# Projections in another order, and two square roots on another engine, in a fused attention and MLP kernel

**Profiler page.** One profiled execution on the slowest core, in us unless ns is written; L12 is line 12 of the kernel. 1 busy time (PEld: TensorE's weight loads), 2 busy tenths in 40 slices (PEclk: granted clock), 3 DMA queues, 4 the chain that ended last, 5 costly groups with the idle time before them and its releaser, 6 DMA issues.

```text
span 1761.1 us, 28293 instructions
## 1 busy us (share of the span) xinstructions
PE 1612.2 (92%) x10680; PEld 476.7 (27%) x10680; DVE 1313.5 (75%) x2618; ACT 987.9 (56%) x1173; POOL 718.7 (41%) x460
## 2 busy tenths in 40 slices
PE   7899999999999999995999499999999999999995
PEld 3232323333332323221444211111111111111122
DVE  5767666666757666742566599999999999999965
ACT  3444555445454545442555307777777777777774
POOL 3577887888787888886233100000000000000012
PEclk8999999999999999997999658999999999999998
DMA  5100000000000000000012520111111211111000
GB/s 114 34 11 13 14 12 9 13 13 8 20 7 14 14 14 13 14 13 17 18 37 59 155 43 10 30 28 30 40 24 24 42 24 24 25 24 24 1 2 24
DMA packets 76217, 46.42 MB, mean 26 GB/s; under 512 B 22158, under 2 KB 74930, under 8 KB 76082
## 3 DMA queue, kind: packets, MB, share of 16 engines
q1 hardware_dynamic: 74738, 43.38, 11.5%
q10 hardware_dynamic: 1344, 1.25, 0.2%
HBM read 25.66 MB, written 9.31 MB: 20 GB/s over the span
## 4 chain that ended last, share of the span: by engine, by line
PE 26%; DVE 18%; ACT 4%; DMA 2%; issue 2%; SPq 1%; POOL 0%; DVEq 0%; ACTq 0%; POOLq 0%
DVE maxpart L1908 16%; PE ps_o L1804 10%; PE ps_r L1766 6%; ACT probs L1725 3%; PE ps_h L1151 3%; PE ps_e L1794 2%; DMA qrows<-maxrow 2%; PE ps_h L1161 1%; PE ps_r L1783 1%; PE ps_g L1246 0%; SPq L1647 0%; DVE prod L1391 0%; PE ps_r L1849 0%; PE ps_u L1172 0%; PE ps_j L1197 0%
## 5 line engine op out<-in xcount | busy, mean ns | idle before, releaser
L1908 DVE TENSOR_REDUCE maxpart<-ps_r 128x1 f32<-128x512 f32 x1024 | 634.5, 682 | 25.6 <-PE ps_r L1766 24.0
L1725 ACT ACTIVATE probs<-ps_e 128x1024 f32<-128x1024 f32 x512 | 504.9, 1023 | 194.3 <-PE ps_e L1794 189.3
L369 POOL TENSOR_TENSOR acc<-acc,probs 128x1024 f32<-128x1024 f32 (+3 forms) x256 | 503.4, 1966 | 76.6 <-ACT probs L422 55.1
L422 ACT ACTIVATE probs<-ps_e 128x1024 f32<-128x1024 f32 (+1 forms) x320 | 285.9, 902 | 369.6 <-PE ps_e L591 123.7
L1766 PE MATMUL ps_r<-krows,qrows 60*128 60x512 bf16 x1024 | 347.1, 402 | 50.0 <-DVE maxpart L1908 17.9
L608 PE MATMUL ps_o<-probs,v 128*64 128x512 f32 (+3 forms) x1280 | 307.7, 560 | 0.2 <-ACT pv_raw L429 0.2
L1690 POOL TENSOR_TENSOR rstd<-veps,power 128x4 f32<-128x4 f32 x8 | 8.1, 1013 | 699.8 <-DVE veps L1958 699.8
L698 DVE TENSOR_REDUCE maxpart<-ps_x 128x2 f32<-128x1024 f32 x192 | 234.5, 1221 | 74.7 <-PE ps_x L516 74.7
L1794 PE MATMUL ps_e<-qrows,krows 62*128 62x512 bf16 x1024 | 279.0, 386 | 3.0 <-DMA qrows<-maxrow 1.3
L1804 PE MATMUL ps_o<-probs,v 128*9 128x512 f32 x2048 | 269.5, 599 | 12.4 <-ACT probs L1725 12.3
L1766 PEld LDWEIGHTS ps_r<-krows,qrows 60*128 60x128 bf16 x1024 | 79.9, 94 | 466.5 <-DVE maxpart L1908 348.3
(11 more groups left out here) (309 smaller groups left out, 1391.7 us busy)
## 6 DMA issues: line engine op xcount, KB each, us to landing
qrows<-q_rows SPq DMA_DIRECT2D x64, 192.0 KB
rbc<-rden SPq DMA_DIRECT2D x128, 64.0 KB, 2.1
q_rows<-parts_q SPq DMA_DIRECT2D x24, 128.0 KB, 2.4
k_rows<-parts_k SPq DMA_DIRECT2D x24, 128.0 KB, 2.4
krows<-k_rows SPq DMA_DIRECT2D x16, 192.0 KB, 5.0
w_rows<-parts_w SPq DMA_DIRECT2D x6, 256.0 KB, 2.3
qrows<-a_rows SPq DMA_DIRECT2D x64, 24.0 KB
qrows<-w_rows SPq DMA_DIRECT2D x64, 24.0 KB
```

Of the source, the lines that this page charges most:

```text
L369: pool.tensor_tensor(acc[:, u % 2, :, o:], acc[:, u % 2, :, o:], probs[:, turn % RING, :, o:], ALU.add)\
L422: act.activation(probs[:, turn % RING, :, o:], ps_e[:, turn % 2, :, o:], ACT.Exp, scale=1.0 / math.sqrt(D0))\
L1725: act.activation(probs[:, HG * (turn % 2) + hh], ps_e[:, e % 2], ACT.Exp).then_inc(s_ex, 1)
L1908: dve.reduce_max(maxpart[:, at:at + 1], ps_r[:, k, :], AX.X).then_inc(s_bf[k], 1)
```

**Starting point.**

| what | us |
|---|---|
| median of three runs | 1762.89 (1761.5 to 1762.89) |
| the profiled execution's own time | 1762.89 |
| its span | 1761.1 |
| TensorE busy, 866 to 900 us | 33.57 of 34.00 |
| VectorE busy, 866 to 900 us | 21.51 |
| ScalarE busy, 866 to 900 us | 19.77 |
| GpSimd busy, 866 to 900 us | 8.98 |
| granted TensorE clock, 866 to 972 us | 1.00 |
| ScalarE: gelu / the scaled copy behind it / eviction of q | 0.69 / 0.72 / 0.67 |
| ScalarE: square root of 128x4 | 0.21 |
| ScalarE: table load for the square root, at 827.8 and at 968.5 | 1.28 each |

**Computes.**

```python
def _L0_ffn_ref(x, w1_w, w1_s, w2_w, w2_s, h1_w, h1_s, h2_w, h2_s, w3_w, w3_s):
    h = jax.nn.silu(_tlin(x, w1_w, w1_s)) * _tlin(x, w2_w, w2_s)
    h = jax.nn.gelu(_tlin(h, h1_w, h1_s), approximate=False)
    h = jax.nn.gelu(_tlin(h, h2_w, h2_s), approximate=False)
    return _tlin(h, w3_w, w3_s)
...
    mixed_q = hidden_states @ wq + bq
    mixed_k = hidden_states @ wk + bk
    mixed_v = hidden_states @ wv + bv
    glo = jnp.mean(mixed_q, axis=1, keepdims=True)
    c = jnp.tanh(mixed_q @ wfq + bfq + (glo @ wfg + bfg))
```

**Patch.** It changes two things. In the chunks 1 to 3 the projections of the chunk before are put elsewhere in the lists: on TensorE q moves behind the first two products of the second hidden layer, f and v change places, and so do their uses of the bank `ps_j`; ScalarE and VectorE follow (q's eviction behind the first gelu, f's behind the last one, `value` directly behind `key` and ahead of the last `hidden_low`). And the two LayerNorms that took ScalarE's square root and VectorE's reciprocal take GpSimd's power of -0.5, as the others do.

```diff
--- before.py
+++ after.py
@@ -879,7 +879,6 @@
         mv = sb("mv", [P, 4, 2])
         veps = sb("veps", [P, 4])
         power = sb("power", [P, 4])
-        root = sb("root", [P, 4])
         rstd = sb("rstd", [P, 4])
         t1 = sb("t1", [P, 4])
         xn = sb("xn", [P, 4, P])
@@ -966,7 +965,7 @@
             T_USES += [("n1", c - 1)] * (c > 0) + [("n0", c + 1)] * (c + 1 < NQ)
         T_USES += [("n1", NQ - 1)]
         T_AT = {use: 2 * n for n, use in enumerate(T_USES)}
-        J_AT = {(kind, c): 4 * c + n for c in range(NQ) for n, kind in enumerate("qkfv")}
+        J_AT = {(kind, c): 4 * c + n for c in range(NQ) for n, kind in enumerate("qkvf")}
         J_AT.update({(kind, NQ - 1): 4 * (NQ - 1) + n for n, kind in enumerate("qfkv")})
         J_FREE = dict(J_AT)
         J_FREE.update({("k", NQ - 1): J_AT["q", NQ - 1] + 1, ("v", NQ - 1): J_AT["q", NQ - 1] + 2})
@@ -1084,6 +1083,7 @@
 
             pool.memset(power[:, :], -0.5).then_inc(s_pw, 1)
             pool.wait_ge(s_pw, 1)
+            inverse_root(0)
             features_low(0)
             for c in range(NQ):
                 for o in range(NH):
@@ -1095,6 +1095,7 @@
                     features_low(c + 1)
                 if c > 0:
                     query_parts(c - 1)
+            inverse_root(T_AT["n1", NQ - 1] // 2)
             query_parts(NQ - 1)
 
         @block.tensor
@@ -1214,19 +1215,18 @@
                 hidden(c, 0, (3,))
                 if c + 1 < NQ:
                     to_tokens("n0", c + 1)
+                hidden(c, 1, (0, 1))
                 if c > 0:
                     project("q", c - 1)
-                hidden(c, 1, (0, 1))
-                if c > 0:
                     project("k", c - 1)
                 hidden(c, 1, (2,))
                 if c + 1 < NQ:
                     to_features("n0", c + 1)
                 if c > 0:
-                    project("f", c - 1)
+                    project("v", c - 1)
                 hidden(c, 1, (3,))
                 if c > 0:
-                    project("v", c - 1)
+                    project("f", c - 1)
             last_layer(NQ - 1)
             c = NQ - 1
             to_tokens("n1", c)
@@ -1251,10 +1251,6 @@
 
         @block.scalar
         def _(act):
-            def square_root(n):
-                act.wait_ge(s_ve, n + 1)
-                act.activation(root[:, :], veps[:, :], ACT.Sqrt).then_inc(s_rt, 1)
-
             def features_out(norm, c):
                 act.wait_ge(s_tp, T_AT[norm, c] + 2)
                 if norm == "n0":
@@ -1300,7 +1296,6 @@
                 else:
                     act.activation(cgate[:, CHUNK[c]], j_bank(kind, c)[:, :], ACT.Copy).then_inc(s_jf, 1)
 
-            square_root(0)
             features_out("n0", 0)
             for c in range(NQ):
                 for o in range(NH):
@@ -1310,20 +1305,19 @@
                 if c > 0:
                     features_out("n1", c - 1)
                 gelu(c, 0, NH - 1)
+                gelu(c, 1, 0)
                 if c > 0:
                     projected("q", c - 1)
-                gelu(c, 1, 0)
                 gelu(c, 1, 1)
                 if c > 0:
                     projected("k", c - 1)
                 gelu(c, 1, 2)
                 if c + 1 < NQ:
                     features_out("n0", c + 1)
+                gelu(c, 1, 3)
                 if c > 0:
                     projected("f", c - 1)
-                gelu(c, 1, 3)
             c = NQ - 1
-            square_root(T_AT["n1", c] // 2)
             features_out("n1", c)
             projected("q", c)
             act.wait_ge(s_fb, 1)
@@ -1368,8 +1362,6 @@
                 dve.tensor_scalar(veps[:, :], mv[:, :, 1], EPS, None, ALU.add).then_inc(s_ve, 1)
                 dve.wait_ge(s_rt, n // 2 + 1)
                 dve.wait_ge(s_ve, n // 2 + 1)
-                if (name, c) in (("n0", 0), ("n1", NQ - 1)):
-                    link(dve.reciprocal(rstd[:, :], root[:, :]))
                 link(dve.tensor_tensor(t1[:, :], rstd[:, :], rstd[:, :], ALU.mult))
                 link(dve.tensor_tensor(t1[:, :], t1[:, :], veps[:, :], ALU.mult))
                 link(dve.tensor_scalar(t1[:, :], t1[:, :], -0.5, 1.5, ALU.mult, ALU.add))
@@ -1475,9 +1467,8 @@
                 hidden_low(c, 1, 2)
                 if c > 0:
                     key(c - 1)
+                    value(c - 1)
                 hidden_low(c, 1, 3)
-                if c > 0:
-                    value(c - 1)
             c = NQ - 1
             residual(c)
             norm("n1", c)
```

**Effect.** Run time went up by 1.0%.

| what | before | after |
|---|---|---|
| median, us | 1762.89 (1761.5 to 1763.77) | 1779.34 (1779.0 to 1783.94) |
| ratio to the kernel before | | 1.0102 (1.0088 to 1.0117) |
| the profiled execution's own time, us | 1762.89 | 1781.96 |
| its span, us | 1761.1 | 1780.2 |
| start of the second attention's first `maxpart`, us | 1011.86 | 1032.28 |

The kernel became slower. The two medians stand 16.5 us apart; by the ratio, which rests on all executions of both kernels, it is 18.0 us (0.0102 x 1762.89), that is 1780.9 us. The last two lines of the table place it: it arises ahead of the second attention (20.4 us in this one execution); behind that the changed kernel took 1.3 us less.

What follows compares the result with a forecast made beforehand. The prediction took TensorE to bound the stage from 866 to 972 us. Its terms, 4.2 + 4.2 + 2.9 for the chunk ends and 1.3 for the roots, gave +12.6 us: 1775.5 us, range 1768.5 to 1779.5.

Steps and rivals of the forecast that it cites:

- The main cause: Before f at a chunk end: f waits for value() behind key() and ends near 904.8 instead of 900.54, +4.2 us.
- The step that failed: Behind f at two chunk ends: the last layer's product and next chunk's gates follow, with nothing added to the +4.2 us.
- k's wait for q: At k's projection through ps_j: k needs q's eviction (0.67 by the table), so TensorE stands 0.7 us.
- The third chunk end: At the third chunk end: key() ends near 969.8, f near 971.6, the residual moves from 971.3 to 974.2, +2.9 us.
- the other two ends: At two chunk ends: f ends later by 4.2 us each, TensorE's stand for q's eviction included.
- The roots: At two LayerNorms: GpSimd's power with hand-over 1.12 us against 0.49, +1.3 us together; dropped table loads give nothing back.

**Why the prediction was wrong.**

The direction and the places were right, the size was not: 12.6 us were forecast, and 18.0 us came by the ratio (1780.9 us), above the upper end of the range, 1779.5 us. In single executions it is seen best in the stage alone, from its first product to the first `maxpart` of the second attention:

| kernel | stage in the profiled execution, us | more than before |
|---|---|---|
| before | 184.02 | |
| the two roots moved, nothing else | 185.08 | 1.06 |
| changed | 204.88 | 20.86 |
| changed, a second trace | 208.02 | 24.00 |
| changed, v read ahead of `key` | 190.72 | 6.70 |
| changed, 17 unused products in the place of each wait before f | 200.57 | 16.55 |
| changed, q at its old place | 199.16 | 15.14 |
| changed, the 17 unused products and q at its old place | 196.12 | 12.10 |

**The main cause, forecast and confirmed.** The f projection became the last of a chunk's four projections through one PSUM bank, and waits until VectorE has read the v projection from it. VectorE does that behind the four steps of `key`. The trace has TensorE standing there three times, 10.3 us in all. With the read of v put ahead of `key`, and everything else as changed, that wait is gone and the kernel takes 1767.56 us against 1761.79, ratio 1.0032 (1.0020 to 1.0044), where the whole change measured 1.0102 (1.0088 to 1.0117).

**The step that failed: the work behind the wait was priced at the durations of a TensorE that had not stood.** The forecast's sum took f's end plus an unchanged rest (the last layer's product and the next chunk's gates) for each chunk, and so put the clock at nothing. But behind a wait of 3.6 us the granted clock often falls to the lower level (0.59 on average over 907.3 to 912.1 us), and the same instructions, f to the second gate product, take 7.72 us instead of 4.85. In the changed kernel's trace this adds 2.87 us at the first chunk end, nothing at the second, and at the third 1.68 us (the eight products of the last layer start 3.41 us before the next ones, 1.73 us before the change): 4.5 us. In the second trace of the same kernel all three ends are hit, and the same count gives 7.4 us. Seventeen useless products in the place of each wait (the filler) show that it is the standing that costs this: the granted clock then stays at 1.00 at all three ends, and the stage takes 4.3 and 7.5 us less than in the two traces without them. With q also at its old place it takes 3.0 us less with the filler than without, where the count of slow products gives 3.25. The times of the whole kernel have the same sign but are less sharp: 1.0091 (1.0078 to 1.0105) with the filler against 1.0102 and, measured a second time, 1.0111 without, and 1.0065 (1.0051 to 1.0078) against 1.0097 (1.0081 to 1.0112) with q at its old place. Without the lower clock the measured time would by its middle value have lain inside the range: 1.0091 is 16.0 us, and 16.6 was the upper end, though the interval reaches beyond it. The Trainium skill, "TensorE: Matmul & The Clock Gate", section "HAM oscillation — how this bites in real kernels", describes products that start cold after each wait for a DMA. Behind these waits for another engine the first trace agrees at the first and third chunk end and not at the second.

**k's wait for q was sized 0.7 us and costs 1.05.** With q's product next to k's, k waits for ScalarE's eviction of q. The idle time in the trace is 0.78 us, but the products on both sides no longer overlap either, so that the next product of `hidden` starts 1.05 us later. At full clock a chunk takes 39.03 us with q moved and 37.98 with q in its old place: 0.35 us more than the forecast for each chunk.

**The third chunk end was sized 2.9 us and costs 4.1 at full clock.** The forecast left the end of `key` at 969.8 us, where it was before the change, on the ground that GpSimd has less to do there. That much was right: the four steps took 3.28 us instead of 3.58. But counted from the chunk's first gate product, their first step started 1.2 us later (32.86 us against 31.66), since k's wait holds up this chunk too and TensorE had two more short waits in it (0.15 and 0.24 us), and so `key` ended 0.9 us later (36.14 against 35.24). The first step alone took 1.38 us instead of 0.83, while GpSimd split q (until 982.2 us). f waited 3.11 us. From the chunk's first gate product to the start of the last layer it is 38.08 us (948.22 to 986.30), against 33.24 (934.50 to 967.74) before: 4.8 us. Of this 0.7 comes back behind it: from the last layer to the product that follows the residual 4.39 us passed before the change, with the last layer waiting 0.31 us for its input, and 3.68 us now at full clock (with the filler). That VectorE and GpSimd hinder each other in such steps the Trainium skill states in "GPSIMD Engine Reference", section "1. Specifications", for steps with two SBUF inputs among others. The trace agrees: a subtraction of 128x512 took 0.69 us with GpSimd idle and 1.59 us with it at work.

**At the other two ends the forecast had 4.2 us, and 4.9 came at full clock** (39.03 - 34.12): 0.35 us of the difference is k's wait, as above; the rest is f's restart from a standing TensorE (0.96 us to the next product instead of 0.86, and no overlap with the product before it).

**The roots were right.** From the start of `veps` to the start of VectorE's first product of roots, 1.39 us and 1.29 us passed with GpSimd's power, against 0.66 each time with ScalarE's root and the reciprocal: 1.4 us together. With the roots alone moved the ratio was 1.0004 (0.9996 to 1.0013), too little to be seen in the time, and the second attention started 1.0 us later. Nothing came back from the two table loads left out: before the change they had ended 1.42 and 4.54 us before ScalarE's root could start.

**The sum as the trace has it.** The three ends at full clock 4.9 + 4.9 + 4.1, the clock behind the waits 4.5, the roots 1.4: 19.8 us, against 20.4 us at the start of the second attention in that execution. The first attention was 0.4 us shorter there, and in the first chunk the clock rose later and cost 0.8 us more, which leaves some 0.2 us open. That last cost isn't in every trace: the granted clock from 835 to 866 us was 0.91 before, 0.92 with the roots alone moved, 0.87 in the changed kernel and 0.93 in it with the filler and q at its old place; its cause stays open. The 7.8 us that the trace has over the forecast's 12.6 are thus the clock (4.5), the sizes at the three ends (2.6) and 0.7 us of small things.

**What to carry to other kernels.**

Where several results share one bank, ask of each reader what it does just before it reads: a short read behind a long unrelated list of steps becomes a wait of the engine that fills the bank, and an exchange of two calls on the reader can take it away. When a change makes a busy TensorE stand for some microseconds, don't price what follows at full clock; look how the same products run behind waits of that length, and widen the range upward, since the loss varies between executions. Count a wait from start to start of the products around it, not by its idle time.

**What the runs showed of the hardware.**

After the same wait of 3.59 us the granted clock fell in some executions and not in others, at the same place of the same kernel: the second chunk end ran its products 0.22 us apart in the first trace, and partly at the lower level in the second, in which the products of the last layer took 2.73 us instead of 1.89. Behind the shorter third wait (3.11 and 3.12 us) it fell in both; behind k's waits of 0.78 us it stayed at 1.00 (866 to 899 us). The changed kernel spread from 1777.8 to 1786.5 us over 21 executions, while with the filler and q in its old place five executions stayed within 1772.8 and 1774.1.

Adding work made the stage faster: with 51 products of 512 columns, used by nothing, it took 200.57 us against 204.88 and 208.02 without, and 196.12 against 199.16 with q at its old place.
